# A transformer layer with routed experts: the remaining hardware loops written out

### What does this kernel compute?

```python
# x: 4 x 1024 x 256 float32; 16 heads of 16; 77 context keys per batch
x = x + block_sparse_attention(layernorm(x), Wq, bq, Wk, bk, Wv, bv)   # blocks of 64
x = x + cross_attention(layernorm(x), ctx)                             # one head of 256
xt = layernorm(x).reshape(-1, 256)                                     # 4096 tokens
scores = softmax(xt @ gate_w.T)                                        # 8 experts
top_vals, top_idx = top_k(scores, 2)
for e in range(8):                                                     # 256 -> 256 -> 256
    h = silu(xt @ w1[e] + b1[e]) * (xt @ w3[e] + b3[e])
    y += combine[:, e] * (h @ w2[e] + b2[e])
z = (silu(xt @ sw1 + sb1) * (xt @ sw3 + sb3)) @ sw2 + sb2              # shared expert
x = x + y + z
```

### What does the change do?

Every `Fori` of the kernel becomes a Python `for`: the bodies are emitted once per turn, with constants where registers held the counter, and the tests on `isinstance(n, int)` now see an integer. `need` leaves a wait out when its value is a constant of zero or less. The expert numbers are still read into registers.

```diff
         def halves(eng, before, after):
             before(0, 0)
-            with eng.Fori(0, BATCH - 1) as b:
+            for b in range(0, BATCH - 1):
                 before(b, 1)
                 after(b, 0)
...
         def each_half(eng, step):
             step(0, 0)
-            with eng.Fori(0, BATCH - 1) as b:
+            for b in range(0, BATCH - 1):
                 step(b, 1, inner=True)
                 step(b + 1, 0, inner=True)
...
             for i in range(lead):
                 step(Block(0, i), range(count))
-            with eng.Fori(0, (count - BUFS) // BUFS) as quad:
+            for quad in range(0, (count - BUFS) // BUFS):
                 for k in range(lead, lead + BUFS):
                     step(Block(quad, 0) + k, None)
...
-            with pool.Fori(0, BATCH) as b:
+            for b in range(0, BATCH):
                 rsqrt(b, 0)
...
-            with sp.Fori(0, 2) as b:
+            for b in range(0, 2):
                 store(b, 0)
...
-            with sp.Fori(2, BATCH) as b:
+            for b in range(2, BATCH):
                 store(b, 0)
...
-            with sp.Fori(1, BATCH) as b:
+            for b in range(1, BATCH):
                 load_unit(b, 0, True)
...
-            with sp.Fori(0, EXPERTS // 2 - 1) as half:
+            for half in range(0, EXPERTS // 2 - 1):
                 for s in range(2):
                     keep_rows(2 * half + s, s)
...
-            with sp.Fori(1, SHARED_BLOCKS // BUFS) as quad:
+            for quad in range(1, SHARED_BLOCKS // BUFS):
...
-            with sp.Fori(1, BLOCKS // BUFS) as quad:
+            for quad in range(1, BLOCKS // BUFS):
...
-            with dve.Fori(0, BATCH - 1) as b:
+            for b in range(0, BATCH - 1):
                 for s in range(2):
                     split(b, s, ahead=(b + 1, s))
```

### Where does the old version spend its time?

The page is one execution under the profiler, slowest core; times in us unless marked ns, Lnnn a source line. Parts: engine busy times, 40 slices in busy tenths (PEclk is TensorE's granted clock), DMA queues, the critical chain, the costliest instruction groups (busy, mean ns, idle before and its releaser), DMA issues.

```text
span 1037.5 us, 29954 instructions
## 1 busy us (share of the span) xinstructions
PE 854.9 (82%) x11046; PEld 600.6 (58%) x11047; DVE 654.4 (63%) x1500; ACT 452.0 (44%) x787; POOL 338.4 (33%) x345
## 2 busy tenths in 40 slices
PE   2999578999898989898987687873599499999991
PEld 1565334555555555555554576763499378888881
DVE  5663477777777767776762477665666356666661
ACT  1331103555555545554555334432244145656551
POOL 5010000111111111111112245344377516777766
PEclk9999897999999999999998565655699799999997
DMA  5647800131313131313000992221443465667642
GB/s 161 209 141 178 260 1 3 34 78 35 78 35 77 34 77 35 77 34 76 4 4 17 303 293 89 81 73 49 168 153 107 140 196 96 101 117 118 115 80 26
DMA packets 107131, 102.54 MB, mean 99 GB/s; under 512 B 13939, under 2 KB 96576, under 8 KB 106896
## 3 DMA queue, kind: packets, MB, share of 16 engines
q1 hardware_dynamic: 90384, 83.65, 28.9%
q0 software_dynamic: 16640, 17.36, 9.4%
HBM read 46.93 MB, written 47.06 MB: 91 GB/s over the span
## 4 chain that ended last, share of the span: by engine, by line
PE 58%; DVE 19%; issue 8%; SPq 6%; DMA 5%; POOL 2%; ACT 1%; DVEq 0%; POOLq 0%; ACTq 0%
PE banks L1502 13%; DVE mx L762 11%; PE banks L1293 10%; PE banks L1515 6%; PE banks L1243 5%; PE banks L1210 4%; SPq L640 3%; PE banks L1244 2%; PE banks L1482 2%; PE banks L1239 2%; SPq L584 2%; PE banks L1266 2%; PE banks L1321 2%; PE banks L1216 2%; PE banks L1455 2%
## 5 line engine op out<-in xcount | busy, mean ns | idle before, releaser
L762 DVE TENSOR_REDUCE mx<-banks 128x1 f32<-128x320 f32 (+2 forms) x576 | 278.8, 523 | 99.7 <-PE banks L1244 65.2
L1080 ACT ACTIVATE probs<-banks 128x640 f32<-128x640 f32 (+1 forms) x288 | 208.5, 776 | 188.8 <-PE banks L1274 159.8
L1502 PE MATMUL banks<-xT,w_hi 128*128 128x256 f16 x896 | 160.8, 278 | 3.8 <-issue 1.8
L1293 PE MATMUL banks<-probs,v 128*32 128x128 f32 (+2 forms) x3840 | 131.6, 274 | 1.2 <-ACT probs L1080 0.5
L1502 PE MATMUL banks<-xT,w_lo 128*128 128x256 f16 x448 | 124.4, 278 | 0.0
L1293 PEld LDWEIGHTS banks<-probs,v 128*32 128x32 f32 x3840 | 90.7, 111 | 29.8 <-issue 6.4
L1502 PEld LDWEIGHTS banks<-xT,w_hi 128*128 (+1 forms) x896 | 89.1, 99 | 18.5 <-issue 5.7
L419 POOL DMA_DIRECT2D q_stack<-mT x64 | 32.0, 506 | 201.7 <-DVE mT L782 201.3
L1243 PE MATMUL banks<-k_stack,q_stack 128*64 128x128 f16 x768 | 87.5, 241 | 12.3 <-DVE mx L762 3.7
L426 POOL TENSOR_TENSOR x_rows<-x_rows,att 128x256 f32<-128x256 f32 x32 | 23.1, 722 | 223.0 <-DVE att L805 223.0
L1150 ACT CAST xT<-banks 128x512 f16<-128x512 f32 x56 | 32.8, 586 | 135.6 <-PE banks L1482 135.6
(11 more groups left out here) (185 smaller groups left out, 1536.2 us busy)
## 6 DMA issues: line engine op xcount, KB each, us to landing
slots<-blank SPq DMA_DIRECT2D x10, 1060.0 KB, 15.8
w_raw<-in_w_all SPq DMA_DIRECT2D x9, 768.0 KB, 5.5
k_stack<-qk_parts SPq DMA_DIRECT2D x96, 64.0 KB, 2.2
q_stack<-qk_parts SPq DMA_DIRECT2D x96, 64.0 KB, 2.1
blk_rows<-slots SPq DMA_DIRECT2D x20, 265.0 KB, 3.1
w_raw<-slots SPq DMA_DIRECT2D x20, 265.0 KB, 3.3
v_rows<-v_out SPq DMA_DIRECT2D x16, 272.0 KB, 4.0
v<-v_rows SPq DMA_DIRECT2D x8, 544.0 KB, 4.3
```

The costliest lines, as they stand in the source:

```text
L762: nc.vector.tensor_reduce(mx[:, pair, col:col + 1], WORK[r][:, 0:width], AX.X, ALU.max).then_inc(work_used[r], 1)
L1080: nc.scalar.activation(probs[q % 3][:, 2 * p:2 * p + 2, 0:width], ST[p][:, :, 0:width], ACT.Exp, scale=SCALE).then_inc(exped[p], 1)
L1293: last = nc.tensor.matmul(PO[32 * k:32 * k + 32, bank, at:at + tokens.stop - tokens.start], V[hf][:, which, key_tile, h * VW:h * VW + 32], ...
L1502: last = nc.tensor.matmul(ps[:, base + r, GROUP * m:GROUP * m + GROUP], w[:, e, which, c, P * m:P * m + P], (x_lo if lo else x_hi)[r][:, c ...
```

### How long did it take before?

| | before |
|---|---|
| time, median of three | 1028.6 us |
| the profiled execution's time | 1039.17 us |
| its span | 1037.5 us, 29954 instructions |
| TensorE busy | 854.9 us (82%), 11046 matmuls |
| VectorE busy | 654.4 us (63%) |
| ScalarE busy | 452.0 us (44%) |
| GpSimd busy | 338.4 us (33%) |
| instruction queues q8 and q14 | 80 and 27 packets, 1.31 and 0.22 MB |
| mean granted TensorE clock | 0.895 |

### What did the forecast say?

Past the attention, it took the routing chain, GpSimd's dispatch and its scatters to bound the kernel, no arithmetic unit alone. Gains of 3 us (cross attention), 1 to 2, 1 and 0.5 made about 6: 1028.6 to 1023 us, range 1012 to 1032.

### What happened to the run time?

Change in run time: +1.6%.

The kernel after takes 1046.53 us (median of four runs, 1044.85 to 1048.98) against 1030.08 us before (median of four as well): ratio 1.0163, 95% interval 1.0123 to 1.0202, so it is slower by 16 us. The profiled execution took 1048.98 us, its span is 1047.2 us and its mean granted clock 0.886 (0.895 before).

A forecast was written before the change was run, and what follows sets the result against it.

The forecast's parts named there:

- Nothing but branches, register additions and waits goes, and straight code has to be fetched: Whole kernel: the diff removes these and adds straight code, altering no scatter, descriptor, scatter's wait or arithmetic; no size given.
- The risk named: Expert stage: loading long code on busy DMA rings stalls GpSimd or TensorE, five times 2 to 3 us, 1035 us; slower 0.14.
- The cross attention, 0.6 us a half and 3 us in all: Cross attention: register and sequencer time saved in each of five halves after the weight wait, 0.6 us each, 3 us.
- The 0.27 us of register and sequencer time: Cross attention: time between the reduce's end at 658.24 and the statistics ready at 658.51, counted towards 0.6 us a half.
- The scatters, 1 to 2 us from a loop's edge: GpSimd's output scatters: one gap at the loop's edge is 1.33 us against 0.30; one or two such give 1 to 2 us.
- The shared blocks gain nothing because the dispatch ends last: Shared blocks: they end before the dispatch does, so what they gain is lost in that wait.
- the 0.5 us for projection and stores: Projection and stores: together they may give a gain of 0.5 us.
- the 1 us between TensorE's expert blocks: Expert blocks: pieces of 0.20 us between blocks, mostly the expert number's load, which stays; about 1 us over 20 blocks.

### Why was the prediction wrong?

**Main cause.** The forecast was 1023 us, 6 us faster; measured were 1046.5 us against 1030.1, ratio 1.0163. With TensorE's projection loop alone written out the kernel took 1049.6 us (ratio 1.0168), and with everything written out but that loop 1029.7 us (0.9979, interval 0.9938 to 1.0019). Writing this loop out adds 321 instructions by the traces, one whole packet of 256 and 65 more, and so moves the edges of TensorE's 16 KB instruction packets by 65 instructions in the attention's code that follows, code that the change leaves as it is. With the loop and without it one packet falls due in each of six bursts of V loads, comes only at the burst's end (in the kernel after 1.4 to 2.3 us later than with V's loads cut), and TensorE stops. The shift moved these stops from the score matmuls into the matmuls with V, and there the clock fell behind each of them. That the place of the edges decides was shown by idle instructions ahead of the program, which only move them: 65 brought 1046.5 us down to 1017.5, with no stop left in the attention, while 256, one whole packet, left the attention at 386.0 us as it was (386.7). That the burst is needed was shown by cutting V's loads to an eighth: the attention fell to 368.8 us.

**How a stop of the same length costs more.** The kernel before stopped as well, 0.7 to 2.1 us behind each of the six bursts, 8.6 us in all where the kernel after has 9.6. After the change the clock of TensorE falls to 0.50, its lower level, behind all six stops; before it did so behind two. Of the 12.0 us that the attention lost in the traces 10.6 are busy time of TensorE at the lower mean clock (0.96 for 0.99), and 1.4 idle time. Why a stop amid the matmuls with V is followed by the fall more often than one amid the score matmuls was not tested.

**"Nothing but branches, register additions and waits goes, and straight code has to be fetched."** The inventory was right. The step that failed was the next one: the sum of 1023 us held only gains and put the fetching of the longer code at nothing, and its cost was looked for only in stages whose loops were written out. The risk named, that code loading meets busy DMA rings, was the right kind at the wrong place: it was put in the expert stage and priced at 12 us (1035 us); it came in the attention, 100 to 370 us behind the loop that caused it, and cost 12.5 us in the traces and 17 in the times of that loop alone. That 12 and 12.5 lie close is chance.

**The cross attention, 0.6 us a half and 3 us in all.** Right in size: a half fell from 17.17 to 16.64 us, and the way from the last output copy to the first dispatch from 176.0 to 173.3 us. But one reading behind it was wrong. The 0.27 us of register and sequencer time between the maximum's reduce and the statistics were none to gain: the chain's 0.08 us is only the part of the reduce that the chain runs through, the reduce itself takes 0.48 us, and the statistics start 0.39 us after it does in both kernels (658.16 and 658.55 us; 639.33 and 639.72).

**The scatters, 1 to 2 us from a loop's edge.** Wrongly read. The gap of 1.33 us was taken for the loop's branch; with the loop gone it was 1.46 us at the same block, and in the kernel that kept GpSimd's loops and wrote out only TensorE's projection loop it did not appear. The stage did shrink from 182.9 to 180.5 us, but it took 177.5 us in that kernel with its loops kept, so its length varies from execution to execution by more than this gain.

**The shared blocks gain nothing because the dispatch ends last.** Right: from the last dispatch to the first scatter pass 26.2 us in both kernels.

**The sum.** Of the small terms, the 0.5 us for projection and stores did not show (the first output copy came at 190.6 us, before at 188.6), and the 1 us between TensorE's expert blocks could not count, as the scatters set the end. Without the attention's 12.5 us the traces give 2.8 us of gain, and 2.4 of these are the scatters; the times of the kernel with all but TensorE's projection loop written out give 2.4 us. Its interval (0.9938 to 1.0019) holds both zero and the 6 forecast, so the gains are neither shown nor refuted.

The Trainium skill ("Runtime: NRT & Kernel Launch", Instruction fetch mechanics) says that each engine's code is refilled in blocks of 16 KiB, 256 instructions, by a DMA queue that its sequencer drives, and that the cost of an edge is mostly hidden. The traces agree with the size (1.52 MB in 93 packets) and with the 256 (23847 instructions of TensorE in them, and the run with 256 idle instructions). They show where "mostly" ends: an edge within a burst of loads cost 1.3 to 1.9 us and the clock behind it. The same section says that kernels prefer loops written out, because a taken branch breaks the fetching ahead; here the loops' edges cost nothing that the times could tell, and writing one out cost 17 us.

### What carries over to other kernels?

Code that a change leaves alone can still change its time, because adding instructions ahead of it moves the places where TensorE waits for its next packet of code. Where a dense stage has one "issue" gap per unit that nothing explains, right behind a burst of loads, compare the times of the instruction packets with the burst; moving code by some tens of instructions, in a place where the engine waits anyway, or thinning the burst may be worth more than the loops (here 361 us of attention against 374 and 387). Take the count of added instructions from the traces, where a matmul is two of them, its weight load and the product; the count made beforehand here was 192 for 321. Before such an effect is ruled out, a difference of 1 to 2% from any edit ahead of such a stage says little about the edit itself (65 increments that do nothing changed this kernel by 29 us).

### What did the runs show of the hardware?

- An instruction packet of TensorE that fell due in a burst of loads (DMA share 1.10 for 4 us) moved only at its end, 1.4 to 2.3 us late. In seven traces with 42 such bursts none moved in a burst's first 2.7 us. In the attention one packet moves every 6.2 to 6.6 us on average.
- A turn of TensorE's projection loop takes 164 instructions written out; three turns written out in place of the loop added 321 to its stored program, and moved the packets behind it by their remainder beyond 256.
- A stop of 1.3 to 1.9 us amid the matmuls with V was followed each time by 3 to 7 us at a granted clock of 0.50, one amid the score matmuls in two cases of six, and that cost more than the stop's own growth: 10.6 us of busy time against 1.4 us of idle time.
- An idle semaphore increment on TensorE took about 0.16 us, so 256 of them delayed its first matmul to 40.48 us (16.65 without them).
